# Attention of a hybrid layer: scores from folded weights, units of four tiles, heads summed in PSUM, loops written out

**Profile.** One profiled execution on the slowest core, in us unless ns is written; L12 is line 12 of the kernel. 1 busy time (PEld: TensorE's weight loads), 2 busy tenths in 40 slices (PEclk: granted clock), 3 DMA queues, 4 the chain that ended last, 5 costly groups with the idle time before them and its releaser, 6 DMA issues. The chain is left out here.

```text
span 4138.5 us, 77816 instructions
## 1 busy us (share of the span) xinstructions
PE 3736.4 (90%) x22130; PEld 2785.0 (67%) x22130; DVE 3482.7 (84%) x5762; ACT 3300.5 (80%) x11298; POOL 2954.1 (71%) x2054
## 2 busy tenths in 40 slices
PE   5999999999999999999999999996776999999977
PEld 3777777677777777777777777774554777777645
DVE  2999999999999999999999999995775666666441
ACT  4999999999999999999999999994233777777531
POOL 1777887888878878878888788785651777777710
PEclk7999999999999999999999999998885999999968
DMA  3000000000000000000000000001101111111217
GB/s 123 22 15 14 21 14 21 14 14 21 14 21 14 14 21 14 21 14 14 21 14 21 14 16 20 14 14 31 34 28 33 53 52 53 52 53 53 95 54 258
DMA packets 97515, 146.90 MB, mean 35 GB/s; under 512 B 12632, under 2 KB 49052, under 8 KB 97244
## 3 DMA queue, kind: packets, MB, share of 16 engines
q1 hardware_dynamic: 93916, 139.78, 11.0%
q10 hardware_dynamic: 3328, 4.46, 0.3%
HBM read 114.05 MB, written 8.91 MB: 30 GB/s over the span
## 5 line engine op out<-in xcount | busy, mean ns | idle before, releaser
L428 POOL TENSOR_TENSOR a_s<-a_s,a_col_inv 128x1024 f32<-128x1024 f32 x512 | 1212.4, 2368 | 542.9 <-DVE a_col_inv L478 542.8
L377 ACT ACTIVATE a_s<-a_ps_s,a_minus_top 128x64 f32<-128x64 f32 x4096 | 1169.8, 414 | 134.2 <-DVE a_minus_top L459 117.7
L311 PEld LDWEIGHTS a_ps_z<-a_v,a_a_t 128*128 128x128 f32 x8192 | 996.4, 193 | 414.6 <-issue 210.3
L311 PE MATMUL a_ps_z<-a_v,a_a_t 128*128 128x128 f32 x8192 | 1020.5, 278 | 134.9 <-DVE acc L499 131.4
L423 POOL TENSOR_TENSOR a_s<-a_s,a_row_inv 128x1024 f32<-128x1024 f32 x512 | 1021.4, 1995 | 76.4 <-DVE a_row_inv L490 76.4
L472 DVE TENSOR_REDUCE a_col_sum<-a_s 128x64 f32<-128x1024 f32 x512 | 999.6, 1952 | 2.7 <-ACT a_s L388 2.3
L325 PE MATMUL a_ps_s<-a_k_t,a_q_t 128*128 128x512 f32 x2048 | 970.5, 596 | 0.7 <-ACT a_v L359 0.7
L377 ACT ACTIVATION_READ_ACCUMULATOR a_s<-a_ps_s,a_minus_top 128x1 f32 x3072 | 817.3, 314 | 0.0
L459 DVE TENSOR_REDUCE a_minus_top<-a_ps_s 128x8 f32<-128x512 f32 x1024 | 686.4, 670 | 31.8 <-PE a_ps_s L325 31.6
L366 ACT ACTIVATE a_a_t<-a_ps_t 128x512 f32<-128x512 f32 x1024 | 608.8, 701 | 22.4 <-PE a_ps_t L37 21.7
L325 PEld LDWEIGHTS a_ps_s<-a_k_t,a_q_t 128*128 128x128 f32 x2048 | 373.5, 193 | 373.3 <-issue 364.5
(11 more groups left out here) (227 smaller groups left out, 5076.7 us busy)
## 6 DMA issues: line engine op xcount, KB each, us to landing
a_xs<-x_t SPq DMA_DIRECT2D x65, 512.0 KB, 3.8
m_reach<-sums SPq DMA_DIRECT2D x128, 256.0 KB, 3.1
ring_w<-in_L_ffn_weight SPq DMA_DIRECT2D x128, 256.0 KB, 7.9
a_ws<-w_att SPq DMA_DIRECT2D x65, 193.0 KB, 3.9
s_x_in<-in_x SPq DMA_DIRECT2D x16, 256.0 KB, 3.2
x_t<-s_x_t ACTq DMA_DIRECT2D x16, 256.0 KB, 3.2
f_x<-in_x SPq DMA_DIRECT2D x16, 256.0 KB, 2.8
u_t_all<-f_u_t SPq DMA_DIRECT2D x16, 256.0 KB, 2.3
```

What stands on the lines that cost most here:

```text
L311: last = nc.tensor.matmul(ps_z[:, u % 4, :], a_t[:, u % 2, i, :], v[:, u // 8, i, :], start=(i == 0), stop=(i == TILES - 1))
L377: last = nc.scalar.activation(s[:, u % QB, g * L:(g + 1) * L], ps_s[:, u % 2, g * L:(g + 1) * L], ACT.Exp, bias=minus_top[:, u % 2, g:g + ...
L428: pool.tensor_tensor(view, view, col_inv[:, u % 2, None, :].to_broadcast([P, F, L]), ALU.mult).then_inc(scaled2, 1)
```

**Old kernel.**

| what | us |
| --- | --- |
| median of 3 timed runs | 4143.41 (4135.47 to 4150.46) |
| the profiled execution's own time | 4140.19 |
| its span in the trace | 4138.5 |
| PE busy | 3736.4 (90%) |
| DVE busy | 3482.7 (84%) |
| ACT busy | 3300.5 (80%) |
| POOL busy | 2954.1 (71%) |
| mean granted clock of TensorE | 0.95 |

**Task.**

```python
q, k, v = proj(wq, bq), proj(wk, bk), proj(wv, bv)        # (b, h, l, f, c)
scores = einsum('bhlfc,bhmgc->bhlfmg', q, k) / sqrt(c)
a = softmax(scores, axis=4)                               # over m, 64 long
a = softmax(a, axis=5)                                    # over g, 16 long
z = einsum('bhlfmg,bhmgc->bhlfc', a, v)
attn_out = z.transpose(...).reshape(b, l, f, c * h) @ wo.T + bo
```

**Modification.** In `setup`, Wq and Wk of each head are multiplied into one matrix `w_score`, with their biases folded into `b_score`; x is neither turned nor stored. In `attention` a batch of x is loaded once and turned by TensorE into `x_q` (queries' order) and `x_k` (keys' order). A unit is four tiles of one head. Per unit one 512-wide matmul makes `q_t` from x, and the scores take `x_k` as moving operand in place of k. A term that belongs to the query alone (`q_bk`) is added again where DVE shifts the near half, since the second softmax sees only differences that it would leave out otherwise. The turned tiles `a_t` are now the 512-wide moving operand against `x_tok` as weights; one further matmul per unit by `w_value` adds up the heads in PSUM. Per half batch the sum is turned back, and POOL adds it to `acc`. The order and the lags of the stages change on each engine, and the loops are written out.

```diff
-            def weigh(t, u, four):
-                pe.wait_ge(turn_copied, 2 * t + 2)
...
-                for i in range(TILES):
-                    last = nc.tensor.matmul(ps_z[:, u % 4, :], a_t[:, u % 2, i, :], v[:, u // 8, i, :],
-                                            start=(i == 0), stop=(i == TILES - 1))
+            def ask(u):
...
+                nc.tensor.matmul(out, k["w_score"][:, h, :], x_q[:, b % 2, 512 * part:512 * part + 512], start=True, stop=True).then_inc(filled, 1)
+            def score(t):
...
+                for half in range(2):
+                    last = nc.tensor.matmul(ps_s[:, t % 2, half * 512:half * 512 + 512], q_t[:, u % 2, j * P:(j + 1) * P],
+                                            x_k[:, b % 2, half * 512:half * 512 + 512], start=True, stop=True)
+            def weigh(u, j):
...
+                for i in (2 * j, 2 * j + 1):
+                    last = nc.tensor.matmul(ps_u[:], x_tok[:, b % 2, i, :], a_t[:, u % 2, i, :], start=(i == 0), stop=(i == TILES - 1))
+            def join(u):
...
+                nc.tensor.matmul(ps_z[:], k["w_value"][:, h, :], u_t[:, u % 2, :], start=(h == 0), stop=(h == H - 1)).then_inc(joined, 1)
...
         @block.scalar
-                    t4, u4 = lagged(n, par, j, 4, first)
-                    far(t, u)
-                    if t4 is not None:
-                        turn_copy(t4, u4, 0)
-                        turn_copy(t4, u4, 1)
-                    if t2 is not None:
-                        second(t2, u2)
-                    near(t, u)
-                    if j in AT:
-                        project_copy(n + 1, 1 - par, AT[j])
+            for n in range(END + 1):
+                turn_copy(n - 7)
+                if joins(n) is not None:          # every fourth n
+                    u_copy(joins(n))
+                second(n - 3)
+                far(n - 1)
+                if b is not None:                 # 5 times per batch
+                    prepare_copy(b, at)
+                if asked(n) is not None:          # every fourth n, the same as joins
+                    ask_copy(asked(n))
+                if ends(n) is not None:           # every 32nd n
+                    end_copy(ends(n))
+                near(n - 1)
+                if ends(n + 1) is not None:
+                    z_copy(ends(n + 1))
...
         @block.vector
-                    if t6 is not None and u6 % 4 == 3:
-                        add(t6, u6, n if j >= 6 else n - 1, 2 * n + (j - 6) // 4)
-                    if j == 0:
-                        order_keys(n + 1, 1 - par, PROJ * (n + 1))
-                    top(t, u, 1)
-                    column_sums(t3, u3)
-                    top(t, u, 0)
-                    column_inverse(t3, u3)
-                    row_sums(t1, u1)
-                    shift(t, u)
-                    row_inverse(t1, u1)
+            for n in range(END + 1):
+                row_sums(n - 2)
+                top(n - 1)                        # one reduction of 128x1024
+                row_inverse(n - 2)
+                whole_offset(n - 1)               # new: tensor_scalar of 128x8
+                column_inverse(n - 5)
+                shift(n - 1)                      # now scalar_tensor_tensor
+                column_sums(n - 4)
```

More of the change, by code:

```diff
@@ L100, in _ @@
[L100 to L108, removed]
+            sp.dma_start(w_qkv[:, 0], d["L0_conv_wq"].rearrange("(c h) d -> c h d", h=H)).then_inc(w_loaded, 16)
@@ L132, in _ @@
[L132 to L141, removed]
+            pe.wait_ge(w_loaded, 32)
@@ new lines, in _ @@
+            pe.wait_ge(masks, 5)
+            for n in range(2):
+                for i in range(4):
+                    last = transpose(nc, ps_w[:, 2 + n, i * P:(i + 1) * P], w_o[:, 4 * n + i::H], k["ident"][:])
+                last.then_inc(wo_turned, 1)
+            pe.wait_ge(b_loaded, 64)
+            pe.wait_ge(bias_scaled, 1)
+            for h in range(H):
+                nc.tensor.matmul(ps_b[:, h:h + 1], w_qkv[:, 1, h, :], b_qkv[:, 0, h:h + 1], start=True, stop=True)
+            for h in range(H):
+                nc.tensor.matmul(ps_b[:, H + h:H + h + 1], w_qkv[:, 0, h, :], b_qkv[:, 1, h:h + 1], start=True, stop=True)
@@ L147, in _ @@
+            nc.tensor.matmul(ps_b[:, 2 * H:3 * H], ones[:], b_qk[:], start=True, stop=True).then_inc(bias_made, 1)
+            for n in range(2):
+                pe.wait_ge(wo_copied, n + 1)
+                for i in range(4):
+                    last = nc.tensor.matmul(ps_w[:, 4 + n, i * P:(i + 1) * P], w_qkv[:, 2, 4 * n + i, :], wo_t[:, 4 * n + i, :], start=True, stop=True)
+                last.then_inc(vo_made, 1)
             pe.wait_ge(bias_spread, 1)
             for h in range(H):
-                last = nc.tensor.matmul(ps_b[:, 0:C], b_vb[:, h, :], wo_t[:, h, :], start=(h == 0), stop=(h == H - 1))
@@ L150, in _ @@
[L150 to L193, removed]
@@ L195, in _ @@
+                last = nc.tensor.matmul(ps_a[:, 0:C], b_vb[:, h, :], wo_t[:, h, :], start=(h == 0), stop=(h == H - 1))
+            last.then_inc(acc_made, 1)
         @block.vector
         def _(dve):
[L197 to L216, removed]
+            dve.wait_ge(b_loaded, 64)
@@ new lines, in _ @@
+            nc.vector.tensor_tensor(b_qk[:], b_qkv[:, 0], b_qkv[:, 1], ALU.mult).then_inc(bias_scaled, 1)
+            dve.wait_ge(blank, 2)
+            nc.vector.scalar_tensor_tensor(out=b_vb[:], in0=ones[:, None, :].to_broadcast([P, H, P]), scalar=float(L),
+                                           in1=b_qkv[:, 2, :, None].to_broadcast([P, H, P]), op0=ALU.mult, op1=ALU.mult).then_inc(bias_spread, 1)
+            dve.wait_ge(acc_made, 1)
+            nc.vector.tensor_tensor(k["acc"][:], ps_a[:, None, 0:C].to_broadcast([P, ALL, C]), b_o[:, None, :].to_broadcast([P, ALL, C]),
+                                    ALU.add).then_inc(rows_made, 1)
@@ L217, in attention @@
+            dve.wait_ge(rows_made, 1)
+def attention(nc, d, k):
+    RING = 8
     NEAR = F // 2
     DVE_SUMS = 10
+    UNIT = 4
+    UNITS = B * 2 * H
+    N = UNITS * UNIT
+    PER_B = 2 * H * UNIT
+    END = N + 16
     with ExitStack() as ctx:
@@ L253, in lagged, with unit, prepared, asked @@
-        def lagged(n, par, j, lag, first):
-            if first and 8 * n + j - lag < 0:
-                return None, None
-            return 8 * n + (j - lag), (8 * par + j - lag) % 16
+        def unit(u):
+            return u // (2 * H), u // H % 2, u % H
+        def prepared(n):
+            b, at = n // PER_B + 1, n % PER_B - 30
+            return b if b < B and 0 <= at < 5 else None, at
+        def asked(n):
+            return n // UNIT + 1 if n % UNIT == 2 and n // UNIT + 1 < UNITS else None
@@ new lines, in joins, with ends, order_of_fills, add @@
+        def joins(n):
+            return (n - 14) // UNIT if n % UNIT == 2 and 14 <= n and (n - 14) // UNIT < UNITS else None
+        def ends(n):
+            u = (n - 16) // UNIT
+            return u if n % UNIT == 0 and n >= 16 and u % H == H - 1 and u < UNITS else None
+        def order_of_fills():
+            fill = {}
+            def add(*what):
+                fill[what] = len(fill)
+            for i in range(5):
+                add("prepare", 0, i)
+            add("ask", 0)
+            for n in range(END + 1):
+                b, at = prepared(n)
+                if b is not None:
+                    add("prepare", b, at)
+                if asked(n) is not None:
+                    add("ask", asked(n))
+                if ends(n) is not None:
+                    add("end", ends(n))
+                if 0 <= n - 6 < N:
+                    add("turn", n - 6, 0)
+                    add("turn", n - 6, 1)
+            return fill
@@ L259, in _ @@
+        fill = order_of_fills()
         @block.sync
         def _(sp):
-            def load(n, par, b, h):
-                sp.dma_start(xs[:, par], d["x_t"][:, bass.ds(b * T, T)]).then_inc(head_loaded[par], 16)
-                sp.dma_start(ws[:, par], k["w_att"][:, h, :]).then_inc(head_loaded[par], 16)
-            load(0, 0, 0, 0)
-            load(1, 1, 0, 1)
-            with sp.Fori(1, pairs) as i:
-                for par in range(2):
-                    n = 2 * i + par
-                    sp.wait_ge(projected, PROJ * (n - 1))
-                    load(n, par, n // H, n % H)
@@ L273, in _ @@
-            sp.wait_ge(projected, PROJ * (2 * pairs - 1))
-            load(2 * pairs, 0, 0, 0)
-        def project(pe, n, par, c):
-            if c == 0:
-                pe.wait_ge(head_loaded[par], 32 * (n // 2) + 32)
-            if not isinstance(n, int) or PROJ * n + c > 0:
-                pe.wait_ge(project_copied, PROJ * n + c)
-            half = slice(512 * (c % 2), 512 * (c % 2) + 512)
-            if c == 2:
-                pe.wait_ge(keys_ordered, n + 1)
-            if c < 4:
-                x = xs[:, par, half] if c < 2 else x_keys[:, half]
```

(221 more changed lines are left out.)

272 lines of the change are left out of this document (89 added, 183 removed).

**Forecast.** VectorE, with ScalarE level at 5.05 us a tile, plus 0.15 for the ring between them, was taken to bound the attention at 5.20: 4143 - 77 - 15 = about 4050 us, 8 times in 10 between 3985 and 4135.

**After the run.** Run time went down by 2.7%.

The changed kernel takes 4031.09 us (median of 4 runs, 4026.06 to 4039.22) against 4141.92 us of the kernel before on the same chips: a ratio of 0.9733, 95% interval 0.9709 to 0.9757, or 111 us less. The two traces differ by 107.8 us (spans 4138.5 and 4030.7), and the difference lies in three places. The first exponential of the attention starts at 52.40 us instead of 81.49: 29.1 us less. From the first tile's exponential to the last one's it takes 2657.3 us instead of 2743.9 (52.40 to 2709.67, 81.49 to 2825.44): 86.7 us less. From the last one's to the end of the adding it takes 35.5 us instead of 26.9: 8.6 us more. Behind that the two traces agree within 1 us.

The account below looks back on a forecast made before the run.

Parts of the forecast that it names:

- VectorE sets the pace, closely followed: Attention before the change: VectorE busy 991 of 1000 us, TensorE 954, ScalarE 949; a tile costs 5.35 us, 5.30 of them VectorE.
- VectorE at 5.05 us a tile: Attention after: key copy (0.25 us a tile) and adding (0.16) leave VectorE, one maximum saves 0.05, offset and shift add 0.15 to 0.2.
- the offset and the heavier shift: New VectorE work in the attention, estimated to cost 0.15 to 0.2 us a tile together.
- one maximum instead of two: VectorE in the attention: two maxima of 670 ns become one, estimated to save 0.05 us a tile.
- ScalarE, forecast at about 5.0 us a tile: Attention: copies worth 0.53 us a tile go and 0.43 come, so ScalarE's 5.07 becomes about 5.0.
- TensorE, forecast below 5.0: Attention: fewer, wider matmuls should bring TensorE below 5.0 us a tile.
- the ring between VectorE and ScalarE: Near, row sums, maximum and far of successive tiles cross engines; with two extra ScalarE copies every fourth step, 0.15 us a tile.
- The rival: ScalarE's two extra copies, 1.4 us every fourth step, lengthen the ring fully: 5.45 us a tile, about 4180 us; slower given 0.11.
- The sum over the attention, 77 us: Attention: 5.20 us a tile, 0.15 less than before, saves 77 us over 512 tiles.
- Start and end, 15 us: Turning x in setup goes (16.0 us busy, 18.6 waiting), exposed first load gives some 10 back, end adds about 10: net 15.

**Why the prediction was right, and what it left out.**

The forecast was 4050 us with a range of 3985 to 4135; 4031 us were measured.

**VectorE sets the pace, closely followed.** Right, and shown from both sides. Without the 2 us copy of the keys alone, the kernel before took 4044.5 us, 98 less; a copy of the same shape put into the changed kernel cost 154 us. The main cause of the measured 111 us is this: the copy of the keys (a step of 6.83 us instead of 4.91 in each of 64 heads, 120 us) and the adding to the accumulator (128 steps of about 5.5 us, 75 us) left VectorE's list. The change gave over half of that back. The 75 us of the adding are read from the steps; left out of the kernel before together with the key copy, it gave only 29 us more than the copy alone, as ScalarE then set the pace.

The written-out loops are no rival but a condition. Alone they made the kernel before 45 us slower. With the key copy gone, though, they took 33 us more off, because a pause of ScalarE at each loop's end is then no longer covered: without the copy and without loops the kernel before took 4011.1 us. That is less than the changed kernel needs, and with the old narrow matmuls, so the wider ones do not explain the gain.

**VectorE at 5.05 us a tile.** Bare steps measured 5.02, and VectorE is busy 973 us while 192 tiles pass, 5.07 a tile. The parts were right as well. With the offset and the heavier shift taken out, a bare step was 4.84, so they cost 0.18 us (forecast 0.15 to 0.2). Against the 4.91 of the kernel before that leaves 0.07 for one maximum instead of two (forecast 0.05), together with whatever the new order does. ScalarE, forecast at about 5.0 us a tile, is busy 5.03, and TensorE, forecast below 5.0, 4.98.

**0.15 us for the ring between VectorE and ScalarE.** Right in size. This is the step with the two extra ScalarE copies in the changed kernel, VectorE and ScalarE only.

```profile
1513.19 0.66 ACT L377 ACTIVATE a_u_t<-a_ps_u 128x512 f32<-128x512 f32 x1
1513.40 1.22 DVE L476 TENSOR_REDUCE a_minus_top<-a_ps_s 128x16 f32<-128x1024 f32 x1
...
1516.79 0.76 ACT L361 ACTIVATE a_q_t<-a_ps_t,b_score 128x512 f32<-128x512 f32 x1
...
1517.36 0.71 ACT L406 ACTIVATE a_s<-a_s 128x512 f32<-128x512 f32 x1
...
1518.11 0.82 DVE L509 TENSOR_REDUCE a_row_sum<-a_s 128x10 f32<-128x640 f32 x1 [0.34 <-ACT a_s L406]
```

The copy at 1516.79 stands in front of the near exponential, and VectorE waits 0.34 us for that one. The step takes 5.44 instead of 5.02 us: 0.42 in every fourth, 0.105 a tile; turning a batch adds about 3.2 us per 64 tiles, and the ends of half batches and smaller waits the rest. 5.02 becomes 5.20. So the size fits, but part of it is the turning of batches, which the forecast did not put into this term. Whether it matters that both copies fall into the same step was not tried; ScalarE's total work, busy 97% here, may bound it just as well. The rival, both copies (1.4 us) paid in full in every fourth step, would have shown a step of 6.4 us, and none is seen but the one per batch where x is turned. Its price was summed wrongly too: 5.05 and 1.4 / 4 are 5.40 us a tile, not 5.45.

**The sum over the attention, 77 us.** 86.7 were measured. The step that was off is the base: 5.35 us a tile was read from 1000 to 2000 us, but from the first tile to the last the kernel before needed 5.37. What the forecast did not see in it was TensorE's clock. It fell to 1.2 GHz 16 times between 100 and 2700 us, each time after TensorE had stood about 2 us behind the late adding, and each fall made the next three tiles about 1.5 us longer together, about 24 us in all. After the change there was neither such a stop nor a fall, and neither in the kernel before without its key copy. The page "TensorE: Matmul & The Clock Gate" of the Trainium skill says in the section "What's actually happening" that the half rate is the resting state, which activity lifts; the trace agrees as far as it goes, with all 16 falls right behind a stop of TensorE.

**Start and end, 15 us.** 20.5 were measured: 29.1 less at the start, where 25 were expected, and 8.6 more at the end, where about 10 were. This is the start of the changed kernel in its timeline.

```profile
20.77 8.69 DVE L158 TENSOR_TENSOR acc<-s_ps_a,s_b_o 128x8192 f32<-128x8192 f32 x1 [10.13 <-PE s_ps_a L147]
...
37.36 1.97 PE L36 MATMUL a_ps_t<-ident,a_x_in 128*128 128x128 f32 x8 [16.63 <-DMA a_x_tok<-in_x]
...
51.14 1.22 DVE L476 TENSOR_REDUCE a_minus_top<-a_ps_s 128x16 f32<-128x1024 f32 x1 [21.68 <-PE a_ps_s L286]
```

Setup ends when acc is filled at 29.5 us; the load of the first batch lies open until 37.4 us, and its turning and the first scores take until 51 us. In the kernel before, the last piece of x was turned at 53.5 us and the first maximum stood at 80.8.

**The whole, in steps.** Going: key copies 120, adding 75, falls of the clock 24, a step of 5.27 instead of 4.91 in each head, where VectorE waits for the scores, 23, together about 242 us. Coming: offset and shift less one maximum 56 (0.11 x 512), the two ScalarE copies 54 (0.42 x 128), batches, ends and small waits about 33, together 143. The difference of 99 is 12 above the 86.7 measured, so single terms are good to some 10 us. The forecast had neither the falls (24) nor the waits for the scores (23) among the gains as terms of their own, and not the turning of batches among the costs; these partly cancel, so that the total came within 20 us of 4031 is in part luck.

**What to carry to other kernels.**

When an engine is busy 99% of a stretch and the others 95%, write down its step times one by one: a 2 us instruction in one step of eight shows there, and nowhere in the means. Expect the gain to stop at the next engine; taking the adding out as well gave 29 us instead of 72 because ScalarE was only 4% behind (949 us busy against 991). And look for what a single long instruction does to others: here the removal of the key copy also took away the stops of TensorE and with them the falls of its clock.

**What the runs showed of the hardware.**

- **A copy on VectorE and work on GpSimd slow each other.** The copy of 128x1024 float32 takes 1.05 us where GpSimd is idle, at the start of the attention, and 1.95 to 2.06 us in its midst; GpSimd's scaling beside it took 2.64 us instead of 1.90. The Trainium skill, page "GPSIMD Engine Reference", section "1. Specifications", lists GpSimd's SBUF interfaces as shared with VectorE and names as contending VectorE's instructions in a two-port mode or with two SBUF inputs. The trace agrees in that both engines slow down; in which mode this copy ran, no run here shows. These are rows of the kernel before, first at the start, then in the midst:

```profile
78.08 1.05 DVE L453 COPY a_x_keys<-a_xs 128x1024 f32<-128x1024 f32 x1 [15.40 <-PE a_ps_p L291]
```
```profile
1498.24 2.05 DVE L453 COPY a_x_keys<-a_xs 128x1024 f32<-128x1024 f32 x1
1499.32 2.64 POOL L423 TENSOR_TENSOR a_s<-a_s,a_row_inv 128x1024 f32<-128x1024 f32 x1
```

- **The end of a loop costs ScalarE a pause of about 1.75 us**, seen in the kernel before once its key copy was left out and no longer covered it; writing the loops out as well took 33 us off in 31 passes. The page "Runtime: NRT & Kernel Launch" of the Trainium skill, section "Instruction fetch mechanics", says that a taken branch out of the part fetched ahead stalls until its target is fetched; the runs show the pause and its going, not the fetch.
- **Writing loops out can cost.** By itself it made the kernel before 45 us slower, with 27 more falls of TensorE's clock from 2.4 to 1.2 GHz, each behind a stop of 2.2 us and each worth 1.5 us.
